# Sorting two middle chunks of a mixture-of-experts layer by expert instead of by group of experts

**Profile.** How to read it: one execution, slowest core, us unless ns; L and a number is a source line. 1 busy time by engine, 2 the same in 40 slices (tenths; PEclk the granted TensorE clock), 3 DMA queues, 4 the chain that set the end, 5 groups by cost and what they waited for, 6 DMA issues and landing times. The chain is left out here.

```text
span 1968.3 us, 40591 instructions
## 1 busy us (share of the span) xinstructions
PE 1591.9 (81%) x15079; PEld 1412.5 (72%) x15110; DVE 1052.3 (53%) x2352; ACT 747.4 (38%) x1301; POOL 503.5 (26%) x437
## 2 busy tenths in 40 slices
PE   7979999999998845866718889886777897987974
PEld 6868788888887745755715666665677886977974
DVE  5736544664466544444665777776453463446442
ACT  4424334343443211433415666662222232332321
POOL 4053121112100343143462333330331203024031
PEclk9989999999999867887868899896688998988987
DMA  6226432143200422345530000005321222123222
GB/s 239 89 84 208 141 132 93 37 141 129 87 24 2 172 86 70 108 131 150 154 90 1 1 2 1 0 1 209 122 87 60 77 66 80 56 66 110 67 77 70
DMA packets 105913, 173.22 MB, mean 88 GB/s; under 512 B 11168, under 2 KB 78880, under 8 KB 104864
## 3 DMA queue, kind: packets, MB, share of 16 engines
q1 hardware_dynamic: 89296, 130.04, 19.9%
q0 software_dynamic: 14016, 40.39, 6.3%
q10 hardware_dynamic: 2448, 0.61, 0.2%
HBM read 87.51 MB, written 83.49 MB: 87 GB/s over the span
## 5 line engine op out<-in xcount | busy, mean ns | idle before, releaser
L116 PE MATMUL e_p_gu<-e_w_hi,e_xt_hi 128*128 (+1 forms) x868 | 263.7, 304 | 30.0 <-issue 19.3
L116 PE MATMUL e_p_gu<-e_w_hi,e_xt_lo 128*128 (+1 forms) x868 | 257.5, 297 | 7.7 <-issue 7.5
L116 PE MATMUL e_p_gu<-e_w_lo,e_xt_hi 128*128 (+1 forms) x868 | 257.4, 297 | 7.2 <-issue 7.2
L1260 DVE SCALAR_TENSOR_TENSOR e_gated<-e_gated,e_share,e_p_gu 128x128 f32<-128x128 f32 x320 | 96.9, 345 | 228.6 <-ACT e_gated L1184 192.2
L116 PEld LDWEIGHTS e_p_gu<-e_w_hi,e_xt_hi 128*128 128x128 f32 x868 | 178.2, 205 | 31.5 <-issue 29.9
L116 PEld LDWEIGHTS e_p_gu<-e_w_lo,e_xt_hi 128*128 128x128 f32 x868 | 178.3, 205 | 10.9 <-issue 10.9
L116 PEld LDWEIGHTS e_p_gu<-e_w_hi,e_xt_lo 128*128 128x128 f32 x868 | 178.4, 206 | 6.9 <-issue 6.9
L1184 ACT ACTIVATE e_gated<-e_p_gu 128x256 f32<-128x256 f32 x160 | 61.2, 384 | 280.1 <-PE e_p_gu L116 227.1
L116 PE MATMUL e_p_y<-e_w_hi,e_hid_hi 128*128 (+1 forms) x434 | 147.8, 341 | 5.4 <-issue 4.2
L1160 POOL DMA_INDIRECT e_xn<-results,e_row_of x64 | 65.3, 1020 | 317.7 <-issue 213.9
L116 PE MATMUL e_p_y<-e_w_lo,e_hid_hi 128*128 (+1 forms) x434 | 127.5, 294 | 0.0
(11 more groups left out here) (329 smaller groups left out, 4426.0 us busy)
## 6 DMA issues: line engine op xcount, KB each, us to landing
results<-e_y SPq DMA_DIRECT2D x81, 256.0 KB, 2.2
e_moved<-rows SPq DMA_DIRECT2D x40, 272.0 KB, 2.9
pa_x<-in_x SPq DMA_DIRECT2D x7, 1536.0 KB, 6.6
e_moved<-rows SPq DMA_DIRECT2D x41, 256.0 KB
w_qk_in<-in_we SPq DMA_DIRECT2D x24, 384.0 KB, 6.3
we_parts<-w_qk_in SPq DMA_DIRECT2D x24, 384.0 KB, 2.3
we_parts<-a_e_lo SPq DMA_DIRECT2D x24, 384.0 KB, 2.4
rows<-a_zero SPq DMA_DIRECT2D x8, 1088.0 KB, 5.8
```

The lines of the kernel that those rows point to most:

```text
L116: mm = eng.matmul(out, lhs[a], rhs[b], start=start and n == 0, stop=stop and n == len(terms) - 1, skip_group_check=skip)
L1260: last = dve.scalar_tensor_tensor(gated[h % 2][:, b, :], gated[h % 2][:, b, :], share[x % 2][:, b, j:j + 1], up[:, b, :], ALU.mult, ALU.mult)
```

**Starting point.**

| what | value |
|---|---|
| median of 3 runs | 1964.07 us (1960.61 to 1970.2) |
| profiled execution, its time | 1970.14 us |
| profiled execution, its span | 1968.3 us |
| busy: PE, DVE, ACT, POOL | 1591.9, 1052.3, 747.4, 503.5 us |
| granted TensorE clock, mean | 0.883 |
| last layer, from the row numbers of its first scatter to the end | 1381.4 to 1968.3 us |
| last layer, first to last gated value | 1415.2 to 1941.7 us |

**Computes.**

```python
def _route(xf, router_weight, router_bias):        # E = 16, N_GROUP = 4, TOPK_GROUP = 2, TOP_K = 4
    scores = jax.nn.sigmoid(xf @ router_weight.T)
    s_choice = scores + router_bias
    sg = s_choice.reshape(T, N_GROUP, per_group)
    group_scores = lax.top_k(sg, 2)[0].sum(-1)
    _, gidx = lax.top_k(group_scores, TOPK_GROUP)
    ...
    _, topk_idx = lax.top_k(masked, TOP_K)          # masked: the two groups alone
    w = jnp.take_along_axis(scores, topk_idx, axis=1)
    w = w / (w.sum(-1, keepdims=True) + 1e-20) * ROUTED_SCALE
    ...
for e in range(E):                                  # width 256 -> 128 -> 256
    y_e = jax.nn.silu(xf @ w_gate[e].T) * (xf @ w_up[e].T) @ w_down[e].T
    out = out + combine[:, e:e + 1] * y_e
h = h + out
```

**Patch.** The two middle chunks (12 and 8 blocks) are sorted by expert: a token's row is scattered four times instead of twice, a pair has one unit instead of four, and its weight is applied in the final sum. The four steps of a pair before are now one, with 64 and 48 sorted blocks in these chunks instead of 28 and 20. In them rows go without the expert weights, and results are stored two pairs behind the loads. The own pairs of a chunk come two chunks ahead of its sorted ones, from the fifth sorted pair on; the second chunk's routing is done in one piece before the first sorted pair, with three empty steps. Scratch tiles are shared; the rest is renaming.

```diff
-MOVES = (("scatter", 0), ("scatter", 1), ("gather", 0), ("scatter", 2), ("gather", 1), ("scatter", 3), ("gather", 2), ("gather", 3))
+MOVES = (("scatter", 0), ("scatter", 1), ("scatter", 2), ("gather", 0), ("scatter", 3), ("gather", 1), ("gather", 2), ("gather", 3))
+PAUSE = 3
+@dataclass
+class Sorting:
+    lists: int
+    members: int
+    k: int
+    entry: int
+    def rooms(self, chunk):
+        return most_blocks((chunk[1] - chunk[0]) * P, self.k, self.lists)
+    def width(self):
+        return ROW if self.members > 1 else D
+BY_GROUP, BY_EXPERT = Sorting(GROUPS, E1 // GROUPS, GROUP_K, 2), Sorting(E1, 1, 4, 1)
+SORTED = (BY_GROUP, BY_EXPERT, BY_EXPERT, BY_GROUP)
...
-            late = own(c + 1) if 1 <= c < len(chunks) - 1 else []
+            late = own(c + 2) if c + 2 < len(chunks) else []
             for j in range(rooms[c] // 2):
-                self.order += [("sorted", c, j)] + late[2 * j:2 * j + 2]
+                self.order += [("sorted", c, j)]
+                if j >= 4:
+                    self.order += late[2 * (j - 4):2 * (j - 4) + 2]
...
+            if i == self.of_move[0]:
+                self.units += [None] * PAUSE
+            self.units += [(i, j) for j in range(1 if own else members[self.order[i][1]])]
...
+        burst = [99, 99] + [0] * (len(chunks) - 2)
+        chosen_in = [6 if by.members > 1 else 10 + math.ceil(n / 6) for by, n in zip(sorting, counts)]
...
-            combine_at[g] = flow.chunk_end[c] + 7 + math.ceil(2.3 * ((first - chunks[c][0]) // 2 + 1))
+            combine_at[g] = flow.chunk_end[c] + combine_step(c, (first - chunks[c][0]) // sorting[c].entry)
...
+            behind = lambda x: x - 2 if flow.order[flow.of_move[x]][1] in single else x
+            done = 0
             for x in range(-LOADS, len(flow.of_move)):
                 if x + LOADS < len(flow.of_move):
                     load(x + LOADS)
-                if x >= 0:
-                    store(x)
+                while x >= 0 and done <= (behind(x) if x + 1 < len(flow.of_move) else x):
+                    store(done)
...
             def scatter(c):
                 pool.wait_ge(routed, c + 1)
                 for n in range(*chunks[c]):
-                    for k in range(GROUP_K):
+                    for k in range(sorting[c].k):
...
+                if flow.order[i][1] in single:
+                    dve.tensor_tensor(gated[h % 2][:], gated[h % 2][:], up, ALU.mult).then_inc(valued, 1)
+                    return
...
+                else:
+                    for n in range(count):
+                        last = dve.max(top[:, n, :], placed[:, n, :])
...
+                then(dve.tensor_tensor(which, per_choice(placed), mine, ALU.is_equal))
+                then(dve.tensor_tensor(which, which, per_choice(comb), ALU.mult))
+                then(dve.tensor_reduce(weight[:, low:high, :], which, AX.X, ALU.add))
...
+                for k in range(by.k):
+                    if by.members > 1:
+                        last = dve.tensor_tensor(rows, rows, got[:, 2 * k:2 * k + 2, :], ALU.add)
+                    else:
+                        last = dve.scalar_tensor_tensor(rows[:, 0, :], got[:, k, :], weight[:, first, k:k + 1], rows[:, 0, :], ALU.mult, ALU.add)
...
                 elif flow.unit(s):
+                    if pending is not None:
+                        for _ in pending:
+                            pass
                     take_logits(flow.units[s][0])
...
                         pending = routing(c)
-                        if c == 0:
-                            for _ in pending:
-                                pass
+                        for _ in range(burst[c]):
+                            next(pending, None)
...
+def combine1(c, entry):
+    wait, apart = ((9, 1.9), (6, 1.9), (7, 2.2), (7, 2.2))[c]
+    return wait + math.ceil(apart * (entry + 1))
```

More of the change, by code:

```diff
@@ L12 @@
 import math
+from dataclasses import dataclass
 from contextlib import ExitStack
@@ L978, in __init__ @@
         self.last_own = [max(i for i, item in enumerate(self.order) if item[:2] == ("own", c)) for c in range(len(chunks))]
-        self.units = [(i, j) for i, own in enumerate(self.is_own) for j in range(1 if own else members)]
+        self.units = []
+        for i, own in enumerate(self.is_own):
+            if i == self.of_move[0]:
+                self.units += [None] * PAUSE
+            self.units += [(i, j) for j in range(1 if own else members[self.order[i][1]])]
         self.first_unit = [self.units.index((i, 0)) for i in range(len(self.order))]
-        self.last_unit = [self.first_unit[i] + (0 if own else members - 1) for i, own in enumerate(self.is_own)]
-        self.hiddens = [sum(not self.is_own[i] for i, _ in self.units[:u]) for u in range(len(self.units))]
-        self.turn_at = [-1 if i < 2 else self.first_unit[i - 1] + 1 if not self.is_own[i - 1] else self.last_unit[i - 2]
+        self.last_unit = [self.first_unit[i] + (0 if own else members[self.order[i][1]] - 1) for i, own in enumerate(self.is_own)]
+        self.hiddens = [sum(unit is not None and not self.is_own[unit[0]] for unit in self.units[:u]) for u in range(len(self.units))]
+        self.before = [sum(unit is not None for unit in self.units[:u]) for u in range(len(self.units))]
+        self.turn_at = [-1 if i < 2 else self.first_unit[i - 1] + 1 if self.last_unit[i - 1] > self.first_unit[i - 1] else self.last_unit[i - 2]
                         for i in range(len(self.order))]
+        self.turn_at[self.of_move[0]] = self.first_unit[self.of_move[0]] - 1
         self.chunk_end = [self.last_unit[max(i for i in self.of_move if self.order[i][1] == c)] for c in range(len(chunks))]
@@ L997, in hidden, with sorted_phase @@
         return unit if unit is not None and not self.is_own[unit[0]] else None
-def grouped_phase(core, experts, top_k, chunks, moves, out):
+def sorted_phase(core, experts, chunks, sorting, moves, combine_step, out):
     nc, d = core.nc, core.dram
     name = "e1_"
-    members = experts // GROUPS
+    top_k = BY_EXPERT.k
     counts = [high - low for low, high in chunks]
-    rooms = [most_blocks(count * P, GROUP_K, GROUPS) for count in counts]
-    count, room = max(counts), max(rooms)
-    flow = Flow(chunks, rooms, members)
-    total = len(flow.units) + 3
-    groups = [(c, first) for c, (low, high) in enumerate(chunks) for first in range(low, high, 2)]
+    rooms = [by.rooms(chunk) for by, chunk in zip(sorting, chunks)]
+    flow = Flow(chunks, rooms, [by.members for by in sorting])
+    total = len(flow.units) + 3
+    entries = [(c, first) for c, (low, high) in enumerate(chunks) for first in range(low, high, sorting[c].entry)]
+    grouped = [c for c, by in enumerate(sorting) if by.members > 1]
+    single = [c for c, by in enumerate(sorting) if by.members == 1]
+    count, room = max(counts), max(rooms)
+    group_count, group_room = max(counts[c] for c in grouped), max(rooms[c] for c in grouped)
+    lists = max(by.lists * n for by, n in zip(sorting, counts))
+    at_member = experts // GROUPS
+    picks = [sum(sorting[flow.order[i][1]].members > 1 for i in flow.of_move[:x]) for x in range(len(flow.of_move) + 1)]
+    rounds = [sum(sorting[c].k - 1 for c, _ in entries[:g]) for g in range(len(entries))]
     LOADS, STORES = 4, 2
@@ L1029, in grouped_phase @@
         y = [sb(f"y{i}", [P, 2, D]) for i in range(STORES)]
[L1030 to L1034, removed]
-        pick_ = [sb(f"pick{i}", [P, count, GROUPS]) for i in range(4)]
@@ L1036, in grouped_phase @@
[L1036 to L1039, removed]
@@ L1040, in grouped_phase @@
-        starts = sb("starts", [P, count])
[L1041 to L1046, removed]
+        yg = [xn[:, top_k * i:top_k * (i + 1), 0:D] for i in range(RING)]
@@ new lines, in sorted_phase @@
+        comb_, scores_, rank_, restart_ = (sb(n, [P, count, experts]) for n in ("comb", "scores", "rank", "restart"))
+        work = sb("work", [P, max(4 * count * experts, experts * max(rooms[c] for c in single))])
+        vals_, above_, equal_, sel_ = (
+            work[:, i * count * experts:(i + 1) * count * experts].rearrange("p (b e) -> p b e", e=experts) for i in range(4))
+        restart_l_ = [sb(f"restart_l{c}", [P, by.lists, counts[c]]) for c, by in enumerate(sorting)]
+        pick_ = [sb(f"pick{i}", [P, count, GROUPS]) for i in range(4)]
@@ new lines, in sorted_phase @@
+        wins, kept_ = sb("wins", [P, BLOCKS, GROUPS]), sb("kept", [P, count, GROUPS])
+        sel_bf_ = sb("sel_bf", [P, lists], BF16)
+        top_, tally_ = sb("top", [P, count, 8]), sb("tally", [P, count])
+        ends_, both_ = sb("ends", [P, group_count, GROUP_K]), sb("both", [P, group_count])
+        nblk_, cum_, base_, ones = (sb(n, [P, experts]) for n in ("nblk", "cum", "base", "ones"))
+        starts = sb("starts", [P, count])
+        reached = sb("reached", [P, group_room, GROUPS + 1])
@@ L1047, in grouped_phase @@
+        in_group = [sb(f"in_group{i}", [P, group_room, GROUPS]) for i in range(2)]
```

(115 more changed lines are left out.)

110 lines of the change are left out of this document (60 added, 50 removed).

**Estimate beforehand.** The prediction took the undisturbed last layer to be bound by TensorE. From 1964 us it took 81 saved, added 51 for requests and 5 for routing: 1939 us, range 1895 to 1990 us.

**Effect.** The kernel now needs 1.0% more time.

The changed kernel takes 1986.99 us (median of 12 runs) against 1965.78 us for the kernel before in the same 12 rounds: a ratio of 1.0104, 95% interval 1.0079 to 1.0130, that is 20 us more. 1939 us was predicted, faster. The runs further down were each taken beside the kernel before, which took 1960.9 us in their rounds (1960.6 us in those of the last run) and not 1965.8; so the distance of a run from the changed kernel is taken from the two ratios, and not from the two times.

A forecast was written before the change was run, and what follows sets the result against it.

The forecast's parts named there:

- Work saved: Last layer, TensorE: units fall from 160 to 120, 95 us less; pairs rise from 40 to 72, 14 us more; 81 us saved.
- The price of a pair: Last layer, TensorE: turning a pair's rows takes 0.43 us; 32 more pairs add 14 us.
- The requests: Last layer, scatter and gather: requests grow from 128 to 208; half of 1.28 us lost for each of 80 more, 51 us.
- The way to a slower kernel: Last layer, sorted pairs: nearly full queues, added requests cost 102 us, fuller queues 15 us; 2005 us; slower by over 0.5%: 0.20.
- The routing ahead: Second chunk's routing before the first sorted pair: TensorE idle 12 us, perhaps 7 given back by first chunk's steps; 5 us net.
- Fuller DMA queues: Sorted pairs: queues about 0.65 full plus 0.28 or more for requests, making loads, stores and fetches late; 15 us more.
- instruction fetches that wait behind the requests: Last layer, while GpSimd sends requests: the reading of why TensorE, VectorE and ScalarE stand still, behind the 51 us.

**Why the prediction was wrong.**

**The main cause.** The time went up by 20 us because sorting by expert doubles the indirect scatter requests of the two middle chunks, from 24 and 16 to 48 and 32, and GpSimd sends each set as one unbroken stream, one request in 1.28 us (in the changed kernel the second set runs on into 12 gather requests without a pause). After the first 8 us or so of such a stream TensorE, ScalarE and VectorE nearly stand still until it ends. TensorE's gaps of over 1 us in the two streams grew from 34 to 90 us. In the whole section of sorted pairs they grew by 74 us, the other 18 in the shorter streams of gather requests, which number 104 in all instead of 64. That eats the 75 us of work that the change saves. For the scatter requests it is shown in both directions (distances from the changed kernel by the ratios to the kernel before of the same rounds): with half of these requests, and everything else of the change kept, the kernel took 1926.2 us, 56 us less than the changed one and 1.8% less than the kernel before; the kernel before with just these requests doubled took 2.6% or 51 us more. The gather requests' share was not tried by itself.

**The second cause** is the routing of the second chunk ahead of the first sorted pair. It moved the first gate activation from 32 to 54 us after the layer's first scatter request. With that routing spread over the first pairs again, and the rest of the change kept, the kernel took 1964.6 us, 17 us less, level with the kernel before.

**Work saved: predicted 81 us, measured 75 us.** The mechanism was right: 40 units less at 2.37 us, 32 pairs more. The price of a pair was too low: besides the 0.43 us of turning its rows, some 0.3 us (changed kernel) to 0.5 us (kernel before) more go by at each pair. A pair sorted by expert takes 3.11 us, not 2.80. I put this down to the register operations that fetch where its weights lie, one load of 0.54 us and two operations of 0.15 us in TensorE's queue; that is a reading of the trace, and no run tried it.

**The requests: predicted 51 us, measured 74 us.** This is the step that failed most. The prediction priced 80 more requests at half of their time each, an average over the kernel before. But the price is not one of each request. A stream costs its length less 6 to 14 us: 12 us for 16 requests, 22 for 24, 33 for 32, 43 for 44, 48 to 56 for 48, and mostly under 2 us for 4. Before, a good part of every stream was free; the requests that lengthen a long stream cost their whole 1.28 us (1.25 to 1.4 us each by the differences between these gaps). I had the single streams of 16 and 24 requests before me, with holes of 12 and 22 us, and the difference of 10 us for 8 requests gives the right price at the margin: 1.25 us. Averaging over all requests hid it. The way to a slower kernel that I named put each added request at its full 1.28 us, 102 us for all 80. In that price it was nearer for the scatter requests, though not in the reason that I gave for it, full DMA queues (see below), nor in the sum: the added gather requests go mostly in streams of 4 to 12 and cost less. The rise itself, to a slower kernel, had a chance of 0.20. The measured 1987 us lies inside the range of 1895 to 1990 us only because the range was wide: the time moved the other way than forecast.

**The routing ahead: predicted 5 us net, measured 17 to 22 us.** This step failed too. I had set 12 us of idle TensorE against 7 us given back by first pairs without routing pieces. The first gate activation comes 22 us later after the first request than before, and nothing is given back: with the routing in pieces TensorE was busy 29.03 of 30 us beside them. With 75 us saved, 74 lost in gaps and 22 at the start, the sum is 21 us more, and 20 was measured.

**Fuller DMA queues: they did not matter.** The prediction's slower case let loads, stores and requests crowd the queues. Where the sorted pairs run without a stream, the queues are 0.59 busy and TensorE works 36.6 of 38 us; TensorE's list of waits in the changed kernel's last layer has no wait on a loaded block. And in the streams the queues are only 0.26 to 0.35 busy. With the scatter rows cut to half of their bytes the first stream moved 54 GB/s at a share of 0.16, its hole stayed as long, and the kernel was, by the ratios, only 5 us faster than the changed one.

**What stands still, and why: open.** I had read the holes as instruction fetches that wait behind the requests. What is shown is narrower: the engines run on for about 8 us and then get one instruction in 1.4 us or less often, even where the program has no wait between them, and TensorE's last gap ends 3 to 7 us after the end of a stream of 16 or more. This looks like a starved supply of instructions, but nothing in the traces shows the supply itself. In the DMA view of the hole from 1433 to 1490 us one instruction packet stands beside 1954 of the requests:

```profile
DMA packets 1955, 5.33 MB, mean 93 GB/s; under 512 B 656, under 2 KB 656, under 8 KB 1954
...
q0 software_dynamic: 1954, 5.32, 25.5%
q14 instruction: 1, 0.01, 0.0%
```

Engines that hardly run need few instructions, though, so the view does not tell a starved fetch from one that nobody asked for. The Trainium skill, "Runtime: NRT & Kernel Launch", section "Instruction fetch mechanics", says that each sequencer fetches its next block through a DMA queue of its own, and that the cost of crossing a block is mostly hidden. Outside the streams the trace agrees: 36.6 of 38 us busy. If the holes are fetches, they are not hidden in them. The Trainium skill, "DMA: Bandwidth & Descriptors", section "Queues, rings and completion order", says that a DMA engine goes round its queues packet by packet; by that rule a fetch should not wait for a whole stream, and the DMA share of 0.26 in the hole leaves room for it. So no run here shows where it waits, if it does.

**What to carry to other kernels.**

Count the indirect requests that a change adds, look how they are strung together, and price each added one at the margin of its stream, not at the mean: here a stream of 16 cost 12 us and one of 32 cost 33 us. Look also at what a new order puts end to end: 32 scatter and 12 gather requests in a row cost 43 us. Tying each request to the progress of the compute engines is worth more than cutting the bytes: 16 requests of the kernel before at one per unit, 2.4 to 2.9 us, instead of one in 1.3 us, made the whole kernel 0.8% or 15 us faster by a wait of one line, where half of the bytes in 80 requests was worth 5 us. And routing that can run in pieces beside matmuls should not be pulled in front of them: pulled ahead it cost 17 us, in pieces it left TensorE at 29 of 30 us.

**What the runs showed of the hardware that I had not expected.**

- A stream of indirect requests from GpSimd at one in 1.28 us lets the other engines run for some 8 us and then all but stops them (20 matmuls in 54 us), at a DMA share of 0.30; at one in 2.4 to 2.9 us it does nothing to them (81 or 82 matmuls in each 10 us, where 83 go without requests, and the clock at 1.00). Streams of scatter and of gather requests look alike in this: 8 scatter requests in a row cost 1 to 4 us of gaps, 8 gather requests 2 to 7.
- The size of the rows did not matter to it: 48 requests of 512 bytes a row gave the same 48 us of gaps as with 1024.
- A hole has a second price: the granted clock is 0.54 to 0.64 over the streams of 44 and 48 requests, and TensorE starts again at the lower level, 1.2 GHz. In the kernel before, from 1648 to 1652 us, it was 0.50 for the first 11 matmuls behind the long gap. There a hole with 12 us of gaps put the units behind it back by 15.5 us.
- At each pair, where TensorE fetches two expert positions into its registers, 0.3 to 0.5 us pass beyond the turn of its rows, although the fetch stands in the program ahead of the products that use it. That it is the fetch was not tried.
